# The second half of the values in iterations 0, 2, 3 and 5, with three groups of loads moved behind it

**Profiler page.** How to read it: one execution, slowest core, us unless ns; L and a number is a source line. 1 busy time by engine, 2 the same in 40 slices (tenths; PEclk the granted TensorE clock), 3 DMA queues, 4 the chain that set the end, 5 groups by cost and what they waited for, 6 DMA issues and landing times.

```text
span 872.9 us, 25421 instructions
## 1 busy us (share of the span) xinstructions
PE 848.0 (97%) x9274; PEld 663.7 (76%) x9274; DVE 713.9 (82%) x1137; ACT 580.2 (66%) x2849; POOL 458.1 (52%) x412
## 2 busy tenths in 40 slices
PE   7899888999999999999999999999999999999997
PEld 6798766777777777777777777777777777777775
DVE  4576888888888888888888888888888888888862
ACT  5425766777677767767776777677667767776640
POOL 5303655555664565566555655655565556555530
PEclk9999878999999999999999999999999999999999
DMA  9893794777887878777877887777777778687675
GB/s 317 258 325 93 173 234 111 195 205 185 204 223 184 202 200 211 182 195 188 218 201 193 210 204 204 184 197 195 202 204 185 201 192 206 163 219 170 166 182 181
DMA packets 83667, 173.74 MB, mean 199 GB/s; under 512 B 17272, under 2 KB 25688, under 8 KB 83288
## 3 DMA queue, kind: packets, MB, share of 16 engines
q1 hardware_dynamic: 83544, 172.14, 75.5%
HBM read 62.63 MB, written 24.90 MB: 100 GB/s over the span
## 4 chain that ended last, share of the span: by engine, by line
PE 90%; DVE 4%; ACT 2%; DMA 2%; SPq 1%; issue 1%; DVEq 0%; ACTq 0%
PE s_bank L502 13%; PE q_bank L476 12%; PE q_bank L477 10%; PE q_bank L478 10%; PE o_bank L534 9%; PE o_bank L535 9%; PE o_bank L536 9%; PE pv_bank L518 9%; ACT probs L666 1%; SPq L333 1%; DVE top L801 1%; DVE wq_lo L767 1%; PE s_bank L393 1%; DMA raw<-wkip 1%; DMA by_key<-blocks 1%
## 5 line engine op out<-in xcount | busy, mean ns | idle before, releaser
L666 ACT ACTIVATE probs<-s_bank,top 128x120 f32<-128x120 f32 x1280 | 439.5, 397 | 182.8 <-DVE ip_s L803 182.8
L666 ACT ACTIVATION_READ_ACCUMULATOR probs<-s_bank,top 128x1 f32 x1280 | 311.7, 243 | 0.0
L899 POOL TENSOR_TENSOR probs<-probs,shares 128x960 f32<-128x960 f32 x160 | 285.2, 1805 | 0.0
L905 POOL TENSOR_TENSOR x_lo<-x_raw,x_hi 128x512 fp32r<-128x512 f32 x75 | 95.3, 1280 | 251.3 <-ACT x_hi L658 251.3
L827 DVE STREAM_TRANSPOSE blocks<-probs 128x1024 f32<-128x1024 f32 x160 | 197.7, 1236 | 2.4 <-POOL probs L899 2.2
L801 DVE TENSOR_REDUCE top<-s_bank 128x8 f32<-128x960 f32 x160 | 184.5, 1153 | 10.7 <-PE s_bank L502 2.3
L476 PE MATMUL q_bank<-x_lo,wq_hi 128*128 128x512 f32 x400 | 169.0, 422 | 0.0
L477 PE MATMUL q_bank<-x_hi,wq_lo 128*128 128x512 f32 x400 | 160.4, 401 | 0.0
L478 PE MATMUL q_bank<-x_hi,wq_hi 128*128 128x512 f32 x400 | 160.3, 401 | 0.0
L502 PEld LDWEIGHTS s_bank<-keys,q_hi 32*128 32x128 f32 x2560 | 108.2, 190 | 38.4 <-issue 37.4
L502 PE MATMUL s_bank<-keys,q_hi 32*128 32x128 f32 x2560 | 128.0, 281 | 5.6 <-ACT probs L666 5.1
(11 more groups left out here) (118 smaller groups left out, 1240.9 us busy)
## 6 DMA issues: line engine op xcount, KB each, us to landing
by_key<-blocks SPq DMA_DIRECT2D x640, 128.0 KB, 2.5
x_raw<-xT SPq DMA_DIRECT2D x76, 256.0 KB, 3.2
residual<-xT SPq DMA_DIRECT2D x75, 256.0 KB, 3.7
outT<-out_sb SPq DMA_DIRECT2D x75, 256.0 KB, 3.3
raw<-wk SPq DMA_DIRECT2D x8, 320.0 KB, 5.1
raw<-wv SPq DMA_DIRECT2D x8, 320.0 KB, 6.4
raw<-wkip SPq DMA_DIRECT2D x8, 320.0 KB, 3.4
raw<-wvip SPq DMA_DIRECT2D x8, 320.0 KB, 7.7
```

The lines of the kernel that those rows point to most:

```text
L666: last = nc.scalar.activation(probs[:, u % 2, j, rt, 0:TEXT], s_bank[:, j, at:at + TEXT], ACT.Exp, bias=top[:, u % 2, j, rt:rt + 1], accum ...
L899: nc.gpsimd.tensor_tensor(part, part, shares[:, slot, 0, 8 * half:8 * half + 8].unsqueeze(2).to_broadcast([P, 8, TEXT]), ALU.mult).then_in ...
L905: nc.gpsimd.tensor_tensor(x_lo[:, c % XRING, :], x_raw[:, c % 2, :], x_hi[:, c % XRING, :].bitcast(F32), ALU.subtract).then_inc(x_lo_done, 1)
```

**Old kernel.**

| | us |
|---|---|
| time, median of 3 runs (lowest, highest) | 877.15 (875.67, 877.79) |
| profiled execution: own time | 874.9 |
| profiled execution: span | 872.9 |
| TensorE busy | 848.0 (97%) |
| VectorE busy | 713.9 (82%) |
| ScalarE busy | 580.2 (66%) |
| GpSimd busy | 458.1 (52%) |
| TensorE's share of the chain that ended last | 90% |

**Computes.**

```python
q = split_heads(x @ w_q)                      # x: (4, 2048, 640)
k, v = split_heads(text @ w_k), split_heads(text @ w_v)        # text: 120 rows of 1024
out_text = merge(softmax(q @ k.T / sqrt(32)) @ v)
k_ip, v_ip = split_heads(ip_h @ w_k_ip), split_heads(ip_h @ w_v_ip)   # 8 rows
out_ip = merge(softmax(q @ k_ip.T / sqrt(32) + mask_ip(boxes)) @ v_ip)
out = (out_text + out_ip) @ w_out + b_out + x
```

**Modification.** The four batches of the second half of the values are made in iterations 0, 2, 3 and 5, on TensorE and VectorE alike. Each is stored one iteration after it is made. The output weights are loaded in iteration 6 where it was iteration 4, the first two residual blocks in iteration 7 where it was 6, and the values of the next batch 8 iterations into a batch where it was 5.

```diff
+    REST = (0, 2, 3, 5)
@@ DMA queue
             for i in range(LAST):
-                if 0 <= i - 1 < B:
-                    keep_rest(i - 1)
+                if i - 1 in REST:
+                    keep_rest(REST.index(i - 1))
                 if i == 1:
                     load_values(0)
+                if i == REST[-1] + 1:
+                    load_wo()
                 if is_unit(i - TURNED):
                     move_blocks(i - TURNED)
-                if i == B:
-                    load_wo()
-                if i == OUT - 2:
+                if i == OUT - 1:
                     sp.wait_ge(v_rest_stored, 16 * B)
                     for p in range(2):
...
-                if rest == G and b + 1 < B:
+                if rest == OUT and b + 1 < B:
                     load_values(b + 1)
@@ TensorE
-                if i < B:
-                    rest_of_values(i)
+                if i in REST:
+                    rest_of_values(REST.index(i))
@@ VectorE
-                if i < B:
-                    read_rest(i)
+                if i in REST:
+                    read_rest(REST.index(i))
```

**After the run.** The kernel now needs 0.90% more time.

| | before | after |
|---|---|---|
| time, median (us) | 876.41 (875.50 to 877.79) | 884.74 (883.34 to 886.43) |
| ratio | | 1.0090, 95% interval 1.0066 to 1.0115 |
| profiled execution: own time, span (us) | 874.9, 872.9 | 883.34, 881.2 |

A forecast was written before the change was run, and what follows sets the result against it. TensorE was taken to bound nearly the whole span. The terms -0.2 (iteration 1), +1.5 (clock in iteration 2) and +3 (iteration 5's block and late weights) gave +4.3 us on 877.15, so 881.4 us, range 873 to 886 us.

The forecast's parts named there:

- What the first eight iterations lose reaches the end undiminished: Whole kernel: TensorE bounds nearly the whole span, so any early gain or loss reaches the end in full.
- Iteration 1 gains at most 0.2 us: Iteration 1 without its value block: scores still wait for the previous unit's exponentials, ended at 76.3 us; term -0.2 us.
- The new hole lowers the clock in iteration 2: After a TensorE hole of some 3 us in iteration 1, iteration 2 pays about 3 us; counted +1.5 us, even chance.
- The value block in iteration 5 fills the hole before the next values: Iteration 5: 3.4 us block fills the 3.39 us hole, delays its scores 3.4 us, iteration 6's to about 125.7 us.
- The weights leave the queue some 12 us later and land near 128 us: Output weights: VectorE's low parts start about 3.5 us later, ahead of maxima releasing iteration 7's scores; term +3 us.
- The other later loads have slack and cost nothing: Loads made later, apart from the output weights: they have slack and add 0 us.
- The way to a faster kernel: Full clock through iterations 1 and 6, weights in time: low-clock loss shrinks about 4 us, about 873.5 us; faster: chance 0.26.

**Why the prediction was right in direction, and which terms were off.**

The kernel was forecast at 881.4 us and took 884.74 us, where it had taken 876.41 us. The direction and the range held, but the forecast loss of 4.3 us was about half of the measured one. The main cause of the loss is the late loads, that of the output weights above all: 1.6 MB that was issued 108.8 us into the run before, and at 123.7 us after.

Two runs show it. With the value blocks left in iterations 0 to 3 and only the loads made late, the kernel took 881.81 us against 877.46 us, a cost of 0.50% or 4.4 us. With the value blocks moved but the weights not loaded at all, and the splits fed from data already on the chip, the cost of the change fell from 0.90% to 0.39%, by about 4.5 us. The second figure is the whole price of the load at its late place; at its old place it had a price too, so it overstates what the lateness adds.

Below, traces are compared by the early stretch, from the first matmul of the first value block in the loop to the values of unit 12, when the pipeline is steady again. It grew from 152.03 to 159.58 us, by 7.55 us. With only the loads late it grew by 4.03 us, of which about 1.5 us are the late load of the next batch's values and some 2.6 us the weights. With the blocks moved and no weights loaded it grew by 3.29 us.

Point by point:

- *What the first eight iterations lose reaches the end undiminished.* Right: 7.55 us were lost by unit 12, and the spans differ by 8.3 us.
- *Iteration 1 gains at most 0.2 us, since its scores wait for the exponentials.* Right. Its value block went, TensorE stood 3.42 us, and the scores started 0.02 us earlier, counted from the first value block.
- *The new hole lowers the clock in iteration 2; 3 us if it does, 1.5 us by an even chance.* Right in kind. It happened in all five traced kernels that have the hole, in two sizes: iteration 2 took 10.2 to 10.3 us in three of them and 11.8 us in two, where it takes 8.7 us at full clock. So the cost was 1.5 or 3.1 us, not 0 or 3. The 1.5 us of the sum were half of a cost of 3 us at an even chance; that the profiled run lost just 1.56 us is luck. With unread matmuls in the hole the clock was 1.00 and the iteration 8.7 us again.
- *The value block in iteration 5 fills the hole before the next values, and delays the scores of iteration 5 by 3.4 us and those of iteration 6 by 1.7 us.* Only partly, and less than said. The hole of 3.39 us became 1.85 us, as the moves that those values wait for were also issued 1.56 us later, counted from the first value block. Counted from the first value block and without the 1.56 us of the clock, the scores of iteration 5 came 2.9 us later than before and those of iteration 6 1.0 us later. (The prediction takes about 7.2 us from one unit's scores to the end of its exponentials; its own two times, 69.3 and 76.3 us, give 7.0.) But the weights had also left iteration 4. Against the kernel with only the loads late, the scores of iteration 6 came 4.8 us later, 3.2 us of them beside the clock: that is nearly the whole block.
- *The weights leave the queue some 12 us later and land near 128 us, and VectorE's low parts start 3.5 us later; 3 us for both.* This is the term that was mis-sized. The issue came 14.9 us later, and the slowest of the five loads took 8.2 us to land, where it had taken 5.3 us. So the splits started at 133.77 us and the low parts at 134.54 us, 9.7 us later than before. From iteration 5 on the changed kernel lost 7.55 - 1.56 = 6.0 us, not 3. That is less than 9.7 us for two reasons: the 9.7 us hold the delay by the clock, and the low parts then ran with GpSimd idle and took 2.30 us instead of 4.65.
- *What stands behind the weights* was not in the prediction at all. The eight moves of the next unit landed in 6.4 us (median), against 2.3 us with no weights ahead of them, so TensorE's values waited 6.46 us as well. With the weights loaded but nobody waiting for them in iterations 6 and 7, the kernel took 882.34 us, between the 880.24 us without the load and the 884.74 us of the change; so both waits cost something: by the early stretch, with the clock in iteration 2 taken off, 3.4 us for the weights and 0.9 us for the moves behind them. By the times the moves cost 2.1 us, and the intervals overlap, so how the 4.3 us divide is only roughly known. Loading the weights ahead of the previous unit's moves, to have them in time, made it worse: 889.23 us, with a wait of 9.82 us for those moves (in its trace some 1.5 us are a longer stretch of low clock in iteration 2).
- *The other later loads have slack and cost nothing.* Wrong by a little: every one of the seven traces with the next batch's values loaded in iteration 8 has a wait of 0.4 to 2.3 us for the moves of unit 7, 0.54 us in the changed kernel; the trace before has none there. No run put that load back alone, so this is read from traces and not isolated.
- *The way to a faster kernel, by a full clock in iteration 6 and weights in time.* Half of it came: the clock in iteration 6 was 1.00 instead of 0.74. Iteration 6 took 8.7 us instead of 10.5, which gave back 1.9 of the 2.9 us that iteration 5 had lost to its block. It bought nothing in the end, since iteration 7 then stood for ScalarE and the moves, and the weights were not in time.

The terms for the changed kernel's early stretch are then: 1.56 us clock after the hole, about 4.3 us for the weights at their late place, about 0.5 us late values, and some 1.2 us left over, together 7.55 us. The last is a difference and not the price of the block in iteration 5: what the kernel before paid for the weights in iteration 4, about 2.2 us up to the scores of iteration 6, is already taken off it. Added back, it gives an estimate of 3.4 us, about the length of a block. Taken the other way round, the late loads alone cost 4.03 us, and moving the blocks on top of that 3.5 us, of which 1.56 us are the clock. Either way the late loads, or the weights among them, are a little over half.

**What to carry to other kernels.**

Filling an idle stretch of the bounding engine can be worth nothing if the filler delays a load whose reader sits in an in-order queue ahead of the critical work: follow the load's place in the queue, then its reader, then what is queued behind each. A load of 1.6 MB must be priced with the small transfers ahead of and behind it, not by its own landing time in a quiet stretch. And taking work out of an iteration that another chain bounds gives no time and may cost the clock of the next one.

**What the runs showed of the hardware.**

A hole of 3.42 us on TensorE, after steady work, was followed by a granted clock of 0.83 or 0.71 over the next iteration, so a part of it at 1.2 instead of 2.4 GHz; five traced kernels with the same hole lost 1.5 us (three) or 3.1 us (two). With the hole filled with matmuls, the next iteration had 1.00. The Trainium skill, "TensorE: Matmul & The Clock Gate", section "What's actually happening", says that a clock gate sets the clock by how busy the engine has been of late; the traces agree, and show that the same hole, at the same place of five kernels that are alike up to there, did not cost the same time in each.

Three float32 subtractions of 128x640 on VectorE took 4.65 and 4.66 us with GpSimd multiplying the probabilities beside them, and 2.30 us when GpSimd had run out of work. The Trainium skill, "SBUF — State Buffer", section "SBUF: two separate sides", says that VectorE operations with two SBUF inputs and GpSimd share one port pair, held for a whole instruction; the traces agree, with twice the time per operation here. With the weights ahead of the moves VectorE waited as well, for 8.25 us, but GpSimd was at work afterwards and the three took 4.66 us; so it is GpSimd's work and not the wait that decides. The effect hides in comparisons: in the changed kernel the work after the long wait was cheaper by 2.3 us.

Eight moves of 128 KB landed in 2.3 us each (median) on their own, and in 6.4 and 6.7 us behind 1.6 MB of weights on the same queue. The Trainium skill, "DMA: Bandwidth & Descriptors", section "Queues, rings and completion order", says that each DMA engine takes the descriptors of one ring in order; the traces agree.
